# First attention: two 64-row score tiles a pair, queries turned like keys, and a new order of the eight steps

**Profile.** How to read it: one execution, slowest core, us unless ns; L and a number is a source line. 1 busy time by engine, 2 the same in 40 slices (tenths; PEclk the granted TensorE clock), 3 DMA queues, 4 the chain that set the end, 5 groups by cost and what they waited for, 6 DMA issues and landing times. The chain is left out here.

```text
span 2593.4 us, 50341 instructions
## 1 busy us (share of the span) xinstructions
PE 2132.8 (82%) x15076; PEld 1430.3 (55%) x15077; DVE 1739.1 (67%) x4198; ACT 1281.3 (49%) x2668; POOL 987.1 (38%) x1491
## 2 busy tenths in 40 slices
PE   3999999999999999999846599999999999541890
PEld 2877877787788787778623233333333333230550
DVE  3666666666666666666567699999889998162234
ACT  1555555555555555555411056766666667510440
POOL 3766666666676666666523200000000000014006
PEclk9999999999999999999967589999999999855895
DMA  3000000000000000000011412121121100300112
GB/s 117 7 13 11 6 11 11 6 11 11 10 7 11 11 6 11 11 6 11 12 57 70 77 21 31 18 30 22 20 32 18 25 11 1 130 21 29 41 42 66
DMA packets 87884, 68.86 MB, mean 27 GB/s; under 512 B 48752, under 2 KB 75888, under 8 KB 87152
## 3 DMA queue, kind: packets, MB, share of 16 engines
q1 hardware_dynamic: 80128, 60.91, 10.5%
q0 software_dynamic: 2048, 4.20, 0.5%
q10 hardware_dynamic: 5616, 2.56, 0.3%
HBM read 48.07 MB, written 19.04 MB: 26 GB/s over the span
## 5 line engine op out<-in xcount | busy, mean ns | idle before, releaser
L1473 DVE TENSOR_REDUCE cmax<-ps_q 128x1 f32<-128x512 f32 x1024 | 640.5, 683 | 71.2 <-PE ps_q L1361 71.1
L1325 ACT ACTIVATE pT<-ps_t 128x1024 f32<-128x1024 f32 x512 | 495.9, 1023 | 291.2 <-PE ps_t L1378 291.1
L460 ACT ACTIVATE pr<-ps_s,nmax 128x320 f32<-128x320 f32 x512 | 265.5, 523 | 415.4 <-DVE nmax L748 414.1
L1361 PE MATMUL ps_q<-ka,qa 62*128 62x512 f32 x1024 | 396.8, 494 | 53.5 <-DMA ka<-parts_dram 26.7
L1361 PEld LDWEIGHTS ps_q<-ka,qa 62*128 62x128 f32 x1024 | 165.2, 191 | 390.4 <-DVE cmax L1473 329.0
L577 POOL TENSOR_SCALAR pr<-pr,prec 128x320 f32<-128x320 f32 x512 | 314.4, 625 | 0.0
L335 PE MATMUL ps_s<-KT,qT 128*128 (+1 forms) x2048 | 308.5, 277 | 0.0
L335 PEld LDWEIGHTS ps_s<-KT,qT 128*128 128x128 f32 x2048 | 283.6, 193 | 19.3 <-issue 12.8
L1298 POOL COPY vg<-v 128x36 f32<-128x36 f32 (+1 forms) x128 | 20.8, 219 | 695.4 <-PE ps_o L1389 695.2
L1389 PE MATMUL ps_o<-pT,vg 128*32 128x512 f32 x2048 | 275.0, 608 | 0.5 <-ACT pT L1325 0.3
L537 POOL TENSOR_TENSOR spare<-spare 128x1 f32<-128x1 f32 x321 | 104.9, 327 | 418.9 <-DVE prec L753 416.5
(11 more groups left out here) (232 smaller groups left out, 3295.3 us busy)
## 6 DMA issues: line engine op xcount, KB each, us to landing
gV<-gk_dram SPq DMA_DIRECT2D x66, 128.0 KB, 2.9
parts_dram<-part SPq DMA_DIRECT2D x16, 512.0 KB, 3.1
qa<-parts_dram SPq DMA_DIRECT2D x128, 64.0 KB
ka<-parts_dram SPq DMA_DIRECT2D x128, 64.0 KB
w<-in_w SPq DMA_DIRECT2D x2, 2048.0 KB, 10.8
xg<-xs_dram SPq DMA_DIRECT2D x40, 64.0 KB, 1.7
xs_dram<-zeros SPq DMA_DIRECT2D x39, 64.0 KB, 2.1
ys_dram<-yo ACTq DMA_DIRECT2D x39, 64.0 KB, 1.6
```

The lines of the kernel that those rows point to most:

```text
L460: e = act.activation(pr[:, p % 2, a * KEYS:(a + 1) * KEYS], ps_s[p % 2][:, a, 0:KEYS], ACT.Exp, bias=nmax[:, p % 2, a:a + 1], scale=1.0, a ...
L1325: act.activation(pT[:, step % 2, 2 * k:2 * k + 2, :], ps_t[k][:, :, :], ACT.Exp, scale=SCALE1).then_inc(t_exp, 1)
L1361: pe.matmul(ps_q[bank(s, (kind, c))][:, :], qa[r, hg, a // 2, k * P:(k + 1) * P], ka[r, hg, a // 2, h * 512:(h + 1) * 512], start=True, st ...
L1473: dve.tensor_reduce(cmax[:, a, k, h:h + 1], ps_q[bank(s, (kind, c))][:, :], AX.X, ALU.max, negate=True).then_inc(unit_read, 1)
```

**Timings so far.**

| what | value |
|---|---|
| time, median of 3 runs | 2598.41 us (2598.11 to 2598.76) |
| profiled execution: its own time, its span | 2595.2 us, 2593.4 us |
| mean granted TensorE clock | 0.919 |
| 500 to 900 us: busy PE, PEld, DVE, ACT, POOL | 371.02, 315.64, 264.35, 221.07, 261.94 us |
| 500 to 900 us: granted clock | 0.99 |
| power instruction of a tile (L61, 128x16), mean | 2.91 us |
| small GpSimd instruction ahead of a scaling (L537), mean | 0.33 us |

**Computes.**

```python
B, N, DIM, HEADS, DH = 4, 1024, 128, 16, 64       # first attention; W = 128, S = 16
q = rotary(x @ Wq) * DH ** -0.5                   # heads of 64
kv = rotary(x @ Wkv)                              # keys and values are one tensor
lkv = layernorm(look_around(windows_of_128(kv)))  # own window and the one before
gkv = layernorm(sum(softmax(seg @ Wproj) * seg for 16 tokens))   # one key a segment, 64 in all
sim = concat(q @ gkv.T, q @ lkv.T)                # 64 + 256 keys, masked
out = softmax(sim) @ concat(gkv, lkv) @ Wout + bout
x = layernorm(x + out)
# then: a ternary linear layer, a second attention (heads of 8), top-1 experts
```

**Change tried.** The two heads of a pair keep their queries and keys in the two halves of the partitions, so that a head's scores are one product over 64 rows and all 320 keys. Queries are projected with tokens on the partitions, rotated like keys (products on VectorE, addition on GpSimd) and turned; ScalarE copies each turned block of queries or keys once. The eight steps of all engines are laid out anew; reciprocal and normalisation of pair p-1 now stand in the step of pair p. The epsilon of the heads' variance is added on VectorE, and GpSimd's inverse root of the heads is one instruction. The masks' blocks follow the two alternating key slots.

```diff
-        def q(n, np_, quad):
-
-            if quad == 0:
+        def q(n, np_, half):
+            if half == 0:
+                pe.wait_ge(rot_products, 2 * n + 1)
+            else:
+                pe.wait_ge(e0_done, n + 1)
+            pe.matmul(ps_r[:, :], xT[:, np_, :], wq[:, half * 512:half * 512 + 512],
+                      start=True, stop=True).then_inc(q_ready, 1)
+
...
+        def query_turn(n, j):
+            pe.wait_ge(qr_done, 2 * n + j // 2 + 1)
+            for k in range(2):
+                h = 4 * j + 2 * k
+                mm = pe.transpose(ps_k[:, k * P:(k + 1) * P], qr[:, h:h + 2, :].rearrange("p h d -> p (h d)"),
+                                  ident[:, :])
+            mm.then_inc(turn_ready, 1)
+
+        def side_turn(t, p):
+
+            pe.wait_ge(turn_copied, 8 * t + p + TURNS)
+            if p < 3:
+                keys_turn(t, 1 + p)
+            elif p == 3:
+                query_turn(t, 3)
+            elif p == 6:
+                keys_turn(t + 1, 0)
+            else:
+                query_turn(t + 1, {4: 0, 5: 1, 7: 2}[p])
...
-        def scores(t, par, p, slots, w):
+        def scores(t, par, p, w):
             if p % 2 == 0:
-                pe.wait_ge(kt_copied, 16 * t + 4 + 2 * p)
-            pe.wait_ge(q_done, 4 * (t + 1))
-
+                pe.wait_ge(turn_copied, 8 * t + {0: 3, 2: 5, 4: 6, 6: 8}[p])
+            if p == 0:
+                pe.wait_ge(kg_copied, t + 1)
             if p >= 2 or not is_first(t):
                 pe.wait_ge(exp_done, PAIRS * t + p - 1)
             bank = ps_s[p % 2]
             for a in range(2):
-                h = 2 * p + a
                 pe.matmul(bank[:, a, 0:KEYS], identb[:, :], masks[:, bass.ds(w, 1), a, :].rearrange("p a k -> p (a k)"),
                           start=True, stop=False)
-                for k, slot in enumerate(slots):
-                    at = LOCAL[a] + k * P
-                    pe.matmul(bank[:, a, at:at + P], qT[:, par, h, :], KT[:, h, bass.ds(slot * P, P)],
-                              start=False, stop=False)
-
-        def seg_scores(t, par, p):
-            bank = ps_s[p % 2]
-            if p == 0:
-                pe.wait_ge(kg_copied, t + 1)
             for a in range(2):
-                h = 2 * p + a
-                mm = pe.matmul(bank[:, a, GLOB[a]:GLOB[a] + NSEG], qT[:, par, h, :], KG[:, h, :], start=False, stop=True)
+                rows = slice(DH * a, DH * a + DH)
+                at = (KLOC, 0)[a]
+                mm = pe.matmul(bank[:, a, 0:KEYS], qT[rows, par, p, :], KT[rows, p, at:at + KEYS],
+                               start=False, stop=True)
             mm.then_inc(scores_ready, 1)
...
+            for a in range(2):
+                pe.matmul(ps_o[DH * a:DH * a + DH, at:at + P], gV[:, par, p, a * DH:(a + 1) * DH], pT[:, 4 * P:5 * P],
+                          start=True, stop=False, skip_group_check=True)
...
                 for p in range(PAIRS):
-                    if p == 5:
-                        logit_turn(n)
-                    scores(t, par, p, slots, t % WIN)
-                    if p:
-                        seg_scores(t, par, p)
-                    if p == 1:
+                    scores(t, par, p, t % WIN)
+                    if p == 0:
+                        kv(n, np_, 0, i + par)
+                    elif p == 1:
                         kv(n, np_, 1)
-                    elif p == 2:
-                        q(n, np_, 1)
-                    elif p == 3:
-                        q(n, np_, 3)
...
                     if p == 0:
-                        seg_scores(t, par, p)
-                    if p == 0:
-                        kv(n, np_, 0, i + par)
...
-                        out_proj(t - 1, np_)
+                    elif p == 4:
+                        logit_turn(n)
+                        q(n, np_, 1)
+                    elif p == 5:
+                        pk_turn(n)
                     elif p == 6:
                         seg_sums(n)
+                    if p == 0 and is_first(t):
+                        side_turn(t, 0)
+                    elif p == 0:
+                        turn(t - 1, PAIRS - 1, (t, 0))
+                    else:
+                        turn(t, p - 1, (t, p))
+                    if p == 2 and not is_first(t):
+                        out_proj(t - 1, np_)
+                    elif p == 7:
+                        seg_turn(n)
 
...
+        def copy_turn(t, p, own, other):
+
+            act.wait_ge(turn_ready, 8 * t + p + TURNS + 1)
+            if p == 3:
+                dst, scale = qT[:, own, 6:8, :], DH ** -0.5
+            elif p in (4, 5, 7):
+                j = {4: 0, 5: 2, 7: 4}[p]
+                dst, scale = qT[:, other, j:j + 2, :], DH ** -0.5
+            elif p < 3:
+                dst, scale = KT[:, 2 * p + 2:2 * p + 4, KLOC + own * P:KLOC + own * P + P], 1.0
+            else:
+                dst, scale = KT[:, 0:2, KLOC + other * P:KLOC + other * P + P], 1.0
+            act.activation(dst, ps_k.rearrange("p (k t) -> p k t", k=2), ACT.Copy, scale=scale).then_inc(turn_copied, 1)
...
+        def add_query(n, half):
+            pool.wait_ge(q_products, 2 * n + half + 1)
+            if not is_first(n):
+                pool.wait_ge(turn_ready, 8 * n - 6 if half == 0 else 8 * n)
+            hs = heads(half)
+            pool.tensor_tensor(qr[:, hs, :], rcq[:, hs, :], rsq[:, hs, :], ALU.add).then_inc(qr_done, 1)
...
-            pool_rsqrt(pool, row(sm, 7), row(sm, 5), eps[:, :], power[:, :], eps_added, 2 * n + 1).then_inc(dev_done, 1)
+            pool.tensor_tensor(row(sm, 7), row(sm, 5), power[:, :], ALU.pow).then_inc(dev_done, 1)
...
-                    if p == 1:
+                    if p:
+                        norm(t, p - 1)
+                    elif not is_first(t):
+                        norm(t - 1, PAIRS - 1)
+                    if p == 0:
                         add_halves(n, 0)
+                    elif p == 1:
+                        add_halves(n, 1)
+                        weigh(n)
+                    elif p == 2:
+                        add_query(n, 0)
                     elif p == 3:
+                        deviation(n)
+                    elif p == 4:
                         keep_values(t, par, 1)
-                    elif p == 4:
-                        deviation(n)
                     elif p == 5:
                         gain(n, 0)
-                    norm(t, p)
-                    if p == 1:
-                        add_halves(n, 1)
-                    elif p == 2:
-                        weigh(n)
-                    elif p == 5:
+                        add_query(n, 1)
+                    elif p == 6:
+                        seg_deviation(n)
                         gain(n, 1)
-                    elif p == 6:
+                    elif p == 7:
                         keep_values(n, 1 - par, 0)
...
+            dve.tensor_tensor(rcq[:, hs, :], r, c, ALU.mult)
+            dve.tensor_tensor(rsq[:, hs, 0:h], r[:, :, h:DH], s0, ALU.mult)
+            dve.tensor_tensor(rsq[:, hs, h:DH], r[:, :, 0:h], s1, ALU.mult).then_inc(q_products, 1)
...
+            dve.scalar_tensor_tensor(row(sm, 8), row(sm, 3), 1.0 / DH, eps[:, :], ALU.mult, ALU.add)
             own.wait(own.done(dve.scalar_tensor_tensor(row(sm, 4), row(sm, 1), 0.25, row(sm, 1), ALU.mult, ALU.mult)))
-            dve.scalar_tensor_tensor(row(sm, 5), row(sm, 3), 1.0 / DH, row(sm, 4), ALU.mult, ALU.add).then_inc(var_done, 1)
...
+            r = ps_g.rearrange("p (k a s) -> p k a s", a=2, s=SPW)
             for a in range(2):
-                c = dve.tensor_copy(KG[:, a:H0:2, bass.ds(w * SPW, SPW)], r[:, :, a, :])
+                rows = slice(DH * a, DH * a + DH)
+                c = dve.tensor_copy(KT[rows, :, bass.ds(KSEG[a] + w * SPW, SPW)], r[rows, :, a, :])
             c.then_inc(kg_copied, 1)
...
                 for p in range(PAIRS):
-                    if p == 0 and not is_first(t):
-                        copy_segments(t, t % WIN)
-                    elif p == 4 and not is_first(t):
-                        residual(t - 1)
+                    maxima(t, p)
+                    if p == 0:
+                        rotate(n, w, 0)
+                    elif p == 1:
+                        rotate(n, w, 1)
+                    elif p == 2:
+                        mark = own.done(stats(n, 1))
+                    elif p == 4:
+                        seg_shift(n, own)
                     elif p == 5:
-                        seg_shift(n, own)
+                        seg_weights(n)
+                        normalise(n, 0, own)
+                    elif p == 6:
+                        add_bias(n, 0)
+                        seg_variance(n, own)
                     elif p == 7:
-                        seg_variance(n, own)
-                    maxima(t, p)
-                    if p < 2:
-                        rotate(n, w, p)
-                    elif p == 2:
```

(196 more changed lines are left out.)

70 lines of the change are left out of this document (25 added, 45 removed).

**Forecast.** A one-step loop through the late reciprocal was taken to bound the first attention: 37.2 us a tile plus 10.7 side work, 1.8 projection and 0.8 copy, about 50 against 38.3; taken as 350 us more, 2950 us, range 2810 to 3070.

**Outcome.** The kernel now needs 19.2% more time.

| | before | after |
|---|---|---|
| time, median of 4 runs | 2598.26 us (2596.17 to 2598.76) | 3097.78 us (3092.86 to 3101.84) |
| ratio, 95% interval | | 1.1924 (1.1903 to 1.1944) |
| profiled execution: time, span | 2595.2, 2593.4 us | 3101.8, 3100.0 us |
| mean granted clock of the span | 0.919 | 0.834 |
| first and last residual (L757, L788) | 113.0, 1292.5 us | 125.3, 1796.8 us |

The account below looks back on a forecast made before the run.

Parts of the forecast that it names:

- the loop closes in one step: First attention: the late reciprocal makes each pair's scores wait on the previous pair's turn, a one-step loop instead of two.
- TensorE's work falls: First attention: 64-row score products and row-wise queries cut TensorE's own work by 4 to 5 us a tile.
- A pair's four 64-row MATMULs of 320 columns: Scores of a pair in the first attention: estimated 1.1 us instead of 1.56 us if row groups overlap in part.
- a step without side work: Loop from scores to next scores in the first attention: 4.65 us, or 37.2 us a tile.
- the normalisation: GpSimd's part of the loop: 2 x 0.63 us, and 0.33 us for the small instruction ahead of it.
- maximum, reciprocal and handovers: Part of the loop: maximum 0.82 us, reciprocal and handovers 0.35 us.
- The side work: Rotation, statistics, weights, normalising, bias and segment variance between maximum and reciprocal or in steps behind: 10.7 us together.
- the projection: Output projection on TensorE, behind a turn and ahead of scores: 1.8 us into the loop.
- the sum: First attention: all loop terms together, about 50 us a tile against 38.3, some 370 us more over 32 tiles.
- the last segment copy: Added to the loop in the first attention: 0.8 us.
- waits that would overlap: Cut made to the summed loop: because some waits overlap, 11 us a tile more, 350 us.
- The power instruction: GpSimd's single power instruction replaces a short addition that bounds nothing; no time put on it.

**Why the prediction had the direction right and the size wrong.**

The kernel went from 2598 to 3098 us, 19% slower; 2950 us was forecast, with 3070 us as the upper end.

**The main cause is the reciprocal that VectorE takes one step late.** The prediction said that in the new order, maximum of p, side work, reciprocal of p-1, normalisation of p-1, turn of p-1, scores of p+1, the loop closes in one step where it had spanned two. That is what happened. With the reciprocal back in the pair's own step and all else as after the change, the kernel took 2678 us, so this one place carries 420 of the 500 us. With the late reciprocal alone put into the kernel before, it took 3173 us. TensorE waits 216 us for normalised probabilities from 300 to 1200 us after the change, 17 us before. With the reciprocal still one step late, but directly behind the maximum and ahead of the side work, it took 2812 us: 286 of the 420 us are side work that came into the loop.

**TensorE's work falls.** The prediction had it fall by 4 to 5 us a tile. It fell by about 4 us (an estimate from busy times), and that gave nothing here: TensorE was busy 35.3 us a tile before, and 42.3 us in a run that filled its waits with idle products (49 a tile, of the identity with itself), of which those are some 10.8 us (98 MATMULs of 0.11 us). A pair's four 64-row MATMULs of 320 columns took 0.74 us from the first to the start of what follows (829.95 to 830.69), with the mask products 1.1 us where nothing else waited (838.61 to 839.72), as I had estimated; before it was 1.56 us. A MATMUL of 128 f32 columns took 0.11 us before (sixteen in 1.78 us), so four of 320 columns one after another would take 1.1 us, not 0.74: the two row groups overlap in part. The Trainium skill, "TensorEngine Tiling (Array Packing)", section "Key Properties", says that different tiles can run their loads and products in parallel; the trace agrees in part, as with a whole overlap they would take 0.55 us (an estimate from the same 0.11 us). The work saved turned into waiting.

**The loop's length.** The prediction put a step without side work at 4.65 us. The one step without any took 4.06 us from maximum to maximum (830.81 to 834.87). The term most off is the normalisation: I took 2 x 0.63 and 0.33 us, the means of before, in which one pair of scalings a tile takes 2.07 us, beside a multiplication on VectorE. In this step the two scalings took 1.04 us and the small instruction 0.19, so the term was 0.36 us too long; maximum, reciprocal and handovers were 0.98 us instead of 1.17. Where VectorE multiplied at the same time the scalings took 1.54 us. The Trainium skill, "GPSIMD Engine Reference", section "Key points", has GpSimd sharing its SBUF interfaces with VectorE, with contention when a VectorE instruction has two SBUF inputs; the trace agrees, 1.54 us beside such a multiplication against 1.04.

**The side work, the projection and the sum.** The terms add up to 50.5 us a tile, given as about 50. With TensorE's waits filled by idle products, which brought the clock from 0.82 to 0.98, a tile took 47.2 us, and 47.8 us in the middle 16 tiles, of which the following are means. Eight steps of 4.06 us are 32.5 us instead of 37.2. The side work adds 10.8 us between maximum and reciprocal, against 10.7 in the sum; that is in part luck, since the two rotations with their waits added 3.8 us where 3.1 had been put and the eight statistics 1.0 where 1.7. The projection adds 1.8 us, as put, and the last segment copy with its turn 1.5 instead of 0.8. Slower scalings and small instructions beside VectorE's work make up the rest, some 1.2 us, which the sum had not as a term of its own. With the reciprocal directly behind the maximum a tile fell from 53.9 to 45.0 us, a part of it by the clock, which rose from 0.82 to 0.89.

**The step that failed: the sum has no term for TensorE's clock.** All its durations were those of a TensorE at full speed, though 50 us a tile for some 34 us of TensorE's work means that TensorE waits. The granted clock of the attention fell from 0.99 to 0.82, with stretches at the lower of the two levels, 1.2 GHz, behind waits of TensorE of 2.0 to 3.6 us; there the output projection took 3.26 us instead of 1.78, and scores and turns, which are in the loop, nearly doubled too (five turns 1.12 us to the next scores instead of 0.60). Idle products in the waits gave 211 us back, 6.7 us a tile, and delayed no turn. The Trainium skill, "TensorE: Matmul & The Clock Gate", section "What's actually happening", says that throttled is the default state and activity releases the throttle; the run with idle products agrees. That run splits the 15.9 us a tile into 9.1 for the loop and 6.7 for the clock. The lower clock came for the most part with the late reciprocal: with the reciprocal back in its own step it was 0.92 without any idle products. The prediction also cut its sum from about 12 to 11 us a tile over before, for waits that would overlap, and so made the miss a little larger; the uncut sum, given as some 370 us, stayed 130 us short as well.

**The power instruction.** The prediction said that it bounds nothing. Alone in the kernel before it gave 2597.6 us against 2596.4 us, a ratio of 1.0006 (0.9997 to 1.0016).

**Not foreseen.** Without the late reciprocal the new layout is still 3.2% slower than the kernel before. 47 of these 81 us went when the normalisation was put ahead of GpSimd's side work (2631 us). The rest stays open; the clock was 0.92 in that kernel and the turn of keys waited 78.9 us from 300 to 1200 us for the bias of the next tile's values.

**What to carry to other kernels.**

In a software pipeline, write for every engine the order of one step and follow the waits around: if the loop from scores to scores closes in one step instead of two, its whole length is the step, however idle the engines are. One small instruction moved behind the next pair's maximum and side work cost 420 us here. And when a sum says that TensorE will wait, price TensorE's parts of the loop at the lower clock too: here that was 211 of the 500 us.

**What the runs showed of the hardware.**

- Idle products in TensorE's waits, about 49 a tile, made a kernel that does more work 211 us faster (3097.8 to 2886.6 us) and took the granted clock from 0.82 to 0.98. TensorE's waits cost this kernel twice, as waiting and as lower clock behind it.
- The same two scalings on GpSimd took 1.04 or 1.05 us in seven of eight steps, where VectorE rested, read PSUM, read one tensor in SBUF or ran only small operations of 128x16, and 1.54 us where it multiplied 128x512 elements with two inputs in SBUF.
- GpSimd's power instruction on 128x16 elements took 2.91 us, before and after; on 128x1 it took 0.56 us.
